# Edge messages of a graph layer: third MLP layer as two wide products, scalar weights scaled in PSUM, vector attributes held in a PSUM bank

### What is the reference?

```python
x = _layernorm(x + lstm_layer(x, edge_index))
# second layer: node_feats = x
s, v = s @ W_up_s * inv, einsum('nui,uw->nwi', v, W_up_v) * inv
h = silu(edge_feats @ A1 + b1)                 # 8 -> 64
h = silu(h @ A2 + b2)                          # 64 -> 64
w0, w1, w2, w3 = split(h @ A3, 4, axis=1)      # 64 -> 4 x 32
ss, vs = s[sender], v[sender]
y_s, y_v = edge_attrs[:, :1], edge_attrs[:, 1:4]
out_s0 = ss * y_s * w0
out_s3 = einsum('eui,ei->eu', vs, y_v) / R3 * w3
out_v1 = ss[:, :, None] * y_v[:, None, :] * w1[:, :, None]
out_v2 = vs * y_s[:, :, None] * w2[:, :, None]
mji = concatenate([out_s0, out_s3, out_v1, out_v2], axis=1)    # 256 per edge
message = segment_sum(mji, receiver, num_segments=num_nodes) / 10.0
x = _layernorm(x + message @ W_out)
```

### What does the change do?

The third MLP layer of a half group was 4 products of 64 channels by 128 columns; it is now 2 products over all 128 channels with a block-diagonal weight of 256 columns, each giving two tiles, and the edge features are laid out on the host to match. ScalarE made 16 products per half group (w0, w1, w2, w3 with their attributes) into two further PSUM banks; it now makes 4, scaling w0 and w2 by the scalar attribute where they lie. The vector attributes of 64 tiles are copied into a PSUM bank by ScalarE (as is the row of slot numbers that the selections compare with), and VectorE multiplies with them itself. VectorE works on whole half groups: six operations instead of three per pair and one reduction. The weights take three banks in rotation instead of two.

```diff
-        a3 = sb("a3", [P, P])
+        a3 = sb("a3", [P, 2 * P])
...
@@ -625,21 +626,22 @@
         h1 = sb("h1", [P, 2, 512])
         h2 = sb("h2", [P, 2, 512])
         sender = sb("sender", [P, 4, HALF, P])
-        msg = sb("msg", [P, 2, HALF, 8, MUL])
-        side = sb("side", [P, 2, HALF, 3, MUL])
+        msg = sb("msg", [P, 2, HALF, 10, MUL])
+        along = sb("along", [P, 2, HALF, 3, MUL])
         select = sb("select", [P, 2, HALF, P])
         wrap = sb("wrap", [P, EDGE_TILES])
 
-        e_rel, e_turn = sem("e_rel"), sem("e_turn")
+        e_turn = sem("e_turn")
         e_feats = [sem("e_feats0"), sem("e_feats1")]
         e_gather = [sem(f"e_gather{i}") for i in range(4)]
         e_p1, e_h1, e_p2, e_h2, e_w, e_scaled = (sem(n) for n in ("e_p1", "e_h1", "e_p2", "e_h2", "e_w", "e_scaled"))
         e_sel, e_msg, e_half, e_acc = (sem(n) for n in ("e_sel", "e_msg", "e_half", "e_acc"))
-        e_side, e_free, e_next = (sem(n) for n in ("e_side", "e_free", "e_next"))
-        e_sems = [e_rel, e_turn, *e_feats, *e_gather, e_p1, e_h1, e_p2, e_h2, e_w, e_scaled,
-                  e_sel, e_msg, e_half, e_acc, e_side, e_free, e_next]
-        mlp_bank, weight_bank, scaled_bank, acc_bank = banks[0], banks[1:3], banks[3:5], banks[5:7]
-        slot_bank = banks[7][:, 0:P].rearrange("p (j n) -> p j n", j=1)
+        e_plain, e_sum, e_side, e_next = (sem(n) for n in ("e_plain", "e_sum", "e_side", "e_next"))
+        e_sems = [e_turn, *e_feats, *e_gather, e_p1, e_h1, e_p2, e_h2, e_w, e_scaled,
+                  e_sel, e_msg, e_half, e_acc, e_plain, e_sum, e_side, e_next]
+        mlp_bank, weight_bank, side_bank, acc_bank = banks[0], banks[1:4], banks[4:6], banks[6:8]
+        side = [bank[:, 0:3 * SUPER].rearrange("p (k n) -> p k n", k=3) for bank in side_bank]
+        place = [bank[:, 3 * SUPER:3 * SUPER + P] for bank in side_bank]
 
         rounds = nc.values_load(rounds_word[0:1, 0:1], min_val=1, max_val=ROUNDS)
 
@@ -689,13 +691,12 @@
                         g, half = divmod(hg, 2)
                         if half == 0:
                             pe.wait_ge(e_h2, g + 1)
-                        if hg >= 2:
-                            pe.wait_ge(e_scaled, 2 * (hg - 1))
-                        for j in range(HALF):
-                            channels = slice(64 * half, 64 * half + 64)
-                            last = pe.matmul(weight_bank[hg % 2][:, j * P:(j + 1) * P],
-                                             h2[channels, g % 2, j * P:(j + 1) * P],
-                                             a3[channels, :], start=True, stop=True)
+                        if hg >= 3:
+                            pe.wait_ge(e_msg, hg - 2)
+                        for j in range(2):
+                            block = 2 * half + j
+                            last = pe.matmul(weight_bank[hg % 3][:, 2 * j * P:2 * (j + 1) * P],
+                                             h2[:, g % 2, block * P:(block + 1) * P], a3[:], start=True, stop=True)
                         last.then_inc(e_w, 1)
 
                     def sum_receivers(hg):
@@ -707,7 +708,7 @@
                             if tile in FIRST and i >= 2:
                                 pe.wait_ge(e_acc, i - 1)
                             last = pe.matmul(acc_bank[i % 2][:, 0:MSG], select[:, hg % 2, j, :],
-                                             msg[:, hg % 2, j].rearrange("p k u -> p (k u)"),
+                                             msg[:, hg % 2, j, 0:8, :].rearrange("p k u -> p (k u)"),
                                              start=(tile in FIRST), stop=(tile in LAST))
                         last.then_inc(e_half, 1)
 
@@ -741,65 +742,72 @@
                             act_e.wait_ge(e_w, 2 * (g - 1))
                         act_e.activation(h2[:, g % 2, :], mlp_bank[:], ACT.Silu, bias=b12[:, 1:2]).then_inc(e_h2, 1)
 
-                    def by_attributes(pair):
-                        hg, i = divmod(pair, 2)
-                        w = weight_bank[hg % 2][:].rearrange("p (j v r u) -> p j v r u", j=HALF, v=2, r=2)
-                        wy = scaled_bank[i][:].rearrange("p (j v k u) -> p j v k u", j=2, v=2, k=4)
+                    def by_scalar_attr(hg):
+                        w = weight_bank[hg % 3][:].rearrange("p (j v r u) -> p j v r u", j=HALF, v=2, r=2)
                         act_e.wait_ge(e_w, hg + 1)
-                        if pair >= 2:
-                            act_e.wait_ge(e_free, pair - 1)
-                        for j in range(2):
-                            tile = hg * HALF + 2 * i + j
-                            for k in range(4):
-                                last = act_e.activation(wy[:, j, :, k, :], w[:, 2 * i + j, :, min(k, 1), :], ACT.Copy,
-                                                        scale=attr[:, k, tile:tile + 1])
+                        for j in range(HALF):
+                            tile = hg * HALF + j
+                            last = act_e.activation(w[:, j, :, 0, :], w[:, j, :, 0, :], ACT.Copy,
+                                                    scale=attr[:, 0, tile:tile + 1])
                         last.then_inc(e_scaled, 1)
 
+                    def load_side(s):
+                        if s >= NSUPER:
+                            return
+                        if s < 2:
+                            act_e.activation(place[s], iota[:], ACT.Copy)
+                        else:
+                            act_e.wait_ge(e_msg, (s - 1) * SUPER // HALF)
+                        act_e.activation(side[s % 2], attr[:, 1:4, s * SUPER:(s + 1) * SUPER], ACT.Copy).then_inc(e_side, 1)
+
+                    load_side(0)
                     for g in range(2):
                         silu1(g)
                         silu2(g)
+                    load_side(1)
                     for g in range(NGROUP):
-                        by_attributes(4 * g)
-                        by_attributes(4 * g + 1)
+                        by_scalar_attr(2 * g)
                         silu1(g + 2)
-                        by_attributes(4 * g + 2)
-                        by_attributes(4 * g + 3)
+                        by_scalar_attr(2 * g + 1)
                         silu2(g + 2)
+                        s, b = divmod(g, SUPER // GROUP)
+                        if s and b == 2:
+                            load_side(s + 1)
 
                 @block.vector
                 def _(dve):
-                    dve.tensor_copy(slot_bank[:, 0], iota[:]).then_inc(e_rel, 1)
-                    dve.wait_ge(e_rel, 1)
-
                     def selections(hg):
                         if hg >= NHALF:
                             return
+                        s = hg * HALF // SUPER
+                        dve.wait_ge(e_side, s + 1)
                         if hg >= 2:
                             dve.wait_ge(e_half, hg - 1)
-                        dve.tensor_tensor(select[:, hg % 2], slot_bank.to_broadcast([P, HALF, P]),
+                        dve.tensor_tensor(select[:, hg % 2],
+                                          place[s % 2].rearrange("p (j n) -> p j n", j=1).to_broadcast([P, HALF, P]),
                                           rel[:, hg * HALF:(hg + 1) * HALF].rearrange("p (j n) -> p j n", n=1)
                                           .to_broadcast([P, HALF, P]), ALU.is_equal).then_inc(e_sel, 1)
 
-                    def products(pair):
-                        hg, i = divmod(pair, 2)
-                        tiles = slice(2 * i, 2 * i + 2)
-                        m, along = msg[:, hg % 2, tiles], side[:, hg % 2, tiles]
-                        row = sender[:, hg % 4, tiles].rearrange("p j (k u) -> p j k u", k=4)
-                        wy = scaled_bank[i][:].rearrange("p (j v k u) -> p j v k u", j=2, v=2, k=4)
-                        dve.wait_ge(e_scaled, pair + 1)
-                        dve.tensor_tensor(along, row[:, :, 1:4, :], wy[:, :, 1, 1:4, :], ALU.mult).then_inc(e_side, 1)
-                        dve.tensor_tensor(m[:, :, 0:4], row[:, :, 0:1, :].to_broadcast([P, 2, 4, MUL]), wy[:, :, 0],
+                    def messages(hg):
+                        s, first = divmod(hg * HALF, SUPER)
+                        y = (side[s % 2][:, :, first:first + HALF].rearrange("p k (j n) -> p j k n", n=1)
+                             .to_broadcast([P, HALF, 3, MUL]))
+                        m, part = msg[:, hg % 2], along[:, hg % 2]
+                        w = weight_bank[hg % 3][:].rearrange("p (j k u) -> p j k u", j=HALF, k=4)
+                        row = sender[:, hg % 4].rearrange("p j (k u) -> p j k u", k=4)
+                        dve.wait_ge(e_gather[hg % 4], 16 * HALF * (hg // 4 + 1))
+                        dve.tensor_tensor(part, row[:, :, 1:4, :], y, ALU.mult)
+                        dve.wait_ge(e_scaled, hg + 1)
+                        dve.tensor_tensor(m[:, :, 0:9:8, :], row[:, :, 0:1, :].to_broadcast([P, HALF, 2, MUL]), w[:, :, 0:2],
```

(26 more changed lines are left out.)

### What did one profiled run look like?

The page is one execution under the profiler, slowest core; times in us unless marked ns, Lnnn a source line. Parts: engine busy times, 40 slices in busy tenths (PEclk is TensorE's granted clock), DMA queues, the critical chain, the costliest instruction groups (busy, mean ns, idle before and its releaser), DMA issues. The chain is left out here.

```text
span 2739.9 us, 33130 instructions
## 1 busy us (share of the span) xinstructions
PE 2140.5 (78%) x10250; PEld 1629.6 (59%) x10250; DVE 1697.9 (62%) x3806; ACT 1517.5 (55%) x4753; POOL 1588.1 (58%) x1672
## 2 busy tenths in 40 slices
PE   6488888888888888888787777777777777777776
PEld 4466777677677677767555545545554555545555
DVE  5456666666666666666646656655665666665667
ACT  3445555554555555555556666666665665665662
POOL 1666666666666666665266666655656556565550
PEclk8689999999999999999878898888988888888889
DMA  8666666666566566665211111111111111111111
GB/s 304 201 187 192 203 198 176 178 177 181 170 182 179 172 174 177 179 178 154 59 45 47 47 45 47 46 44 43 49 46 43 44 45 46 46 48 41 42 39 48
DMA packets 121052, 309.62 MB, mean 113 GB/s; under 512 B 29058, under 2 KB 42604, under 8 KB 120876
## 3 DMA queue, kind: packets, MB, share of 16 engines
q0 software_dynamic: 93264, 273.00, 35.6%
q1 hardware_dynamic: 27612, 34.51, 3.7%
HBM read 288.14 MB, written 19.26 MB: 112 GB/s over the span
## 5 line engine op out<-in xcount | busy, mean ns | idle before, releaser
L662 POOL DMA_INDIRECT sender<-table,src_index x832 | 786.9, 946 | 551.5 <-issue 291.1
L367 POOL DMA_INDIRECT shared<-gates,seq_index x833 | 790.3, 949 | 497.0 <-issue 222.0
L754 ACT ACTIVATE bank<-bank,attr 128x64 f32<-128x64 f32 x3328 | 701.6, 359 | 3.7 <-DVE msg L793 2.2
L390 PE MATMUL bank<-ident,shared 128*128 128x128 f32 x3332 | 497.1, 294 | 230.9 <-DVE h_lo L465 164.9
L443 ACT ACTIVATE bank<-bank,bias 128x512 f32<-128x512 f32 (+1 forms) x663 | 399.1, 634 | 480.2 <-PE bank L402 340.4
L709 PE MATMUL bank<-msg,select 128*128 128x256 f32 x1664 | 524.3, 462 | 127.5 <-issue 72.6
L390 PEld LDWEIGHTS bank<-ident,shared 128*128 128x128 f32 x3332 | 423.5, 152 | 324.6 <-DVE h_lo L465 201.6
L709 PEld LDWEIGHTS bank<-msg,select 128*128 128x128 f32 x1664 | 351.1, 226 | 239.0 <-issue 124.1
L696 PEld LDWEIGHTS bank<-a,h 64*128 64x128 f32 x1664 | 231.2, 212 | 324.1 <-issue 228.7
L790 DVE TENSOR_TENSOR side<-sender,bank 128x192 f32<-128x192 f32 x416 | 146.6, 352 | 401.6 <-ACT bank L754 250.5
L489 DVE TENSOR_TENSOR shared<-bank,shared 128x512 f32<-128x512 f32 (+1 forms) x208 | 136.5, 656 | 400.8 <-ACT shared L443 264.1
(11 more groups left out here) (88 smaller groups left out, 2261.3 us busy)
## 6 DMA issues: line engine op xcount, KB each, us to landing
shared<-gates,seq_index POOLq DMA_INDIRECT x833
sender<-table,src_index POOLq DMA_INDIRECT x832
gates<-shared SPq DMA_DIRECT2D x49, 256.0 KB, 4.0
feats<-attr_in SPq DMA_DIRECT2D x13, 256.0 KB
x<-x_nodes_in SPq DMA_DIRECT2D x12, 256.0 KB
table<-up SPq DMA_DIRECT2D x12, 256.0 KB, 2.3
out<-x SPq DMA_DIRECT2D x12, 256.0 KB
shared<-x_t_in SPq DMA_DIRECT2D x3, 704.0 KB, 9.5
```

Of the source, the lines that this page charges most:

```text
L367: pool.indirect_dma_start(out=rows[:, k % SLOTS, j, :], out_offset=None, in_=t["gates"], in_offset=bass.IndirectOffsetOnAxis(ap=seq_index[ ...
L390: last = pe.matmul(bank[:, j * P:(j + 1) * P], rows[:, k % SLOTS, j, cols], ident[:], is_transpose=True, start=(j == 0), stop=False, skip_ ...
L662: pool.indirect_dma_start(out=sender[:, hg % 4, j, :], out_offset=None, in_=t["table"], in_offset=bass.IndirectOffsetOnAxis(ap=src_index[: ...
L754: last = act_e.activation(wy[:, j, :, k, :], w[:, 2 * i + j, :, min(k, 1), :], ACT.Copy, scale=attr[:, k, tile:tile + 1])
```

### How long did it take before?

| | us |
|---|---|
| median of 3 runs | 2736.47 (2732.53 to 2761.2) |
| profiled execution, its own time | 2741.73 |
| span of its trace | 2739.9 |
| PE busy | 2140.5 (78%) |
| DVE busy | 1697.9 (62%) |
| ACT busy | 1517.5 (55%) |
| POOL busy | 1588.1 (58%) |

### What was expected?

The loop between engines, with ScalarE in it, was taken to bound the edge stage, then gather issue at 5.0 us. With jitter 5.2 us: (6.27 - 5.2) x 208 = 223 us saved, 2736 - 223 = 2513; predicted 2515 us, range 2475 to 2600.

### Faster or slower?

New time over old: 1.0193, so slower.

The changed kernel takes 2793.85 us (median of 10 runs, 2775.68 to 2808.47) against 2738.6 us of the kernel before, run beside it (10 runs): a ratio of 1.0193, 95% interval 1.0156 to 1.0229. It is 2% slower where 8% faster was forecast. Ratios with an interval are worked out from the single runs with the slow ones left out, so they can differ a little from the quotient of two medians.

The account below looks back on a forecast made before the run.

Parts of the forecast that it names:

- ScalarE's stream of instructions runs dry.: Edge stage: ScalarE's 157.3 + 141.3 us of 1,200 standing "remote" is a dry instruction stream; should fall to about a third.
- The next limit is the gather issue, 5.0 us per half group.: Gather issue on POOL: 946 ns plus 0.305 us is 1.25 us, 5.0 us per half group, the next limit.
- Removal of 2.5 us of ScalarE work: Edge stage: 12 of 16 ScalarE products go, at 0.21 us each 2.5 us per half group, in the loop.
- TensorE level, VectorE 4.1 us: Third layer on TensorE stays level (1.30 to 1.26 us per half group); VectorE gets 0.3 us more, so 4.1 us.
- The strongest way to the other side: VectorE and receiver sums in series at TensorE's low clock: 4.1 + 2.5 us per half group, about 2,800 us; slower 0.05.

### Why was the prediction wrong?

The forecast was 2515 us, from 5.2 us for a half group (4 tiles, 4 gathers) in place of 6.27; the kernel took 2793.85 us, 1.9% more than before (1.0156 to 1.0229), at 6.56 us for a half group.

**The main cause** is that GpSimd's 832 software gathers, issued back to back 1.25 us apart, hold back TensorE's completions: ScalarE and VectorE see finished products microseconds late, in bouts (10.2 us in the timeline of the changed kernel, with waits of up to 16.3 us), and the messages, and with them the next gathers, stop until the bout is over. The profile calls such a wait "remote": it found no instruction that had just ended and could have released it. With the gathers left out the changed kernel took 2310.44 us where the kernel before, on that chip, took 2814.2; a half group took 3.96 us instead of 6.56, and 7.4 us of late waits were left of 908 in 1,200 us. With plain transfers of the same bytes in their place it took 2270.56 us, without a late wait. With the gathers spaced 1.55 us apart by a memset no completion was late either. The removed ScalarE work was not what bounded the stage.

**"ScalarE's stream of instructions runs dry."** This reading of the 298.6 us of remote waits was the step that failed first. With the gathers spaced 1.55 us apart by a memset, the same ScalarE instructions ran with no remote wait at all in 1,200 us. The waits were for TensorE's completions. The forecast had them fall to a third, since ScalarE had fewer instructions; they rose from 298.6 to 546.6 us on ScalarE and from 77.8 to 361.0 us on VectorE's selections. The trace of before held the sign, in a row of its waits:
```profile
DVE select L779 <- remote: 77.8, 43, 7.4
```
VectorE had such waits as well, and in these places both engines wait for TensorE. In that trace 272 of 479 semaphore updates by TensorE came over 1 us after the modelled end of their matmul.

**"The next limit is the gather issue, 5.0 us per half group."** The 946 + 305 ns are what GpSimd takes to issue a gather, and were right as that (944 + 286 ns after). They are not the rate at which the stage can take gathers. Over 400 us the mean spacing was 1.64 us, and slowing the issue to 1.39 us by a memset made the kernel 4.3% faster (2696.19 against 2818.44 us on one chip), with a gather every 1.50 us on average. At 1.55 us the gathers set the pace without disturbing TensorE, and the kernel took 2744.44 us, 0.9972 of before. So the best pace that any run with software gathers reached is 1.50 us a gather, 6.0 us a half group, not 5.0. The gain left by that, (6.27 - 6.0) x 208 = 56 us, is the 2.1% that the kernel paced at 1.39 us saved.

**Removal of 2.5 us of ScalarE work.** Right in size: 250.59 us of busy time in 400 became 90.50, and VectorE's wait for ScalarE's products fell from 213.6 to 50.3 us in 1,200. It gave nothing, for the late completions took more than that: remote waits of the silus and selections rose from 376 to 908 us.

**TensorE level, VectorE 4.1 us.** Right, a little high: the third layer costs 1.18 us against 1.30 before, VectorE 3.94 us. Neither bounded the stage. Halving the passes of the receiver sums took TensorE's busy time from 256 to 192 us in 400 and left the time at 2804.72 us in one run, 0.997 of the kernel before.

**The strongest way to the other side** was VectorE and the receiver sums in series, 6.6 us a half group and 2,800 us. The number came, but by luck: the series did not. In the changed kernel's own trace a half group outside the bouts takes about 4.3 us, and without gathers the same loop takes 3.96 us with VectorE 99% busy.

**Why slower, and not the same.** This part is read from the traces and is not isolated. The sign goes with the spacing of the gathers: back to back the change costs 1.9% to 2.4% (1.0193 and 1.0239), while with both kernels paced at 1.39 us it saves about 1.8% (0.9787 of before against 0.9963), an estimate, as the two paced kernels ran at different times, where the kernel before took 2752.4 and 2808.77 us. One reading is that a loop that is faster between bouts gives GpSimd longer uninterrupted runs: 766 gathers with 79 stops for messages before, 736 with 54 stops after, thus 9.7 and 13.6 gathers a run, and the bouts grew with them (longest 9.4 and 16.3 us). But the kernel paced at 1.39 us had 35 gathers a run (801 with 23 stops) and bouts of at most 13.9 us, so the length of the runs alone does not set them. Part of the slowdown may be the wide third layer: with that product alone narrow again the ratio to before was 1.0039 (1.0009 to 1.0069), but at a time when the kernel before took 2814.2 us and the changed kernel was not run. The same pace in the kernel before changed it by 0.4% (0.9926 to 1.0001), though a gain was expected, and its remote waits were 542 us after 376, so the picture is not complete: there ScalarE's products also stand in the loop (201.0 us of VectorE's waits). What in a software gather holds TensorE's completions, its issue on GpSimd, its descriptors or its scattered rows, was not separated.

### What carries over to other kernels?

When a wait is "remote" on one core, find out which semaphore it is and when its setter's work ended; if that was microseconds earlier, the wait is not for that engine's work, and shortening the work of the loop may give nothing: here 2.5 us less of ScalarE in each half group did not. Before a gain is computed against the issue time of software gathers, leave the gathers out once, or replace them by plain transfers: here that showed a loop of 3.96 us inside a stage of 6.5. If they must stay, try spacing them evenly, and measure it: a memset of 165 ns ahead of each made this kernel 4.3% faster, and the kernel before by at most 0.7%.

### What did the runs show of the hardware?

- TensorE's completions reach other engines long after their matmuls' records end (up to 12.7 us by the records of semaphore updates, 203 of 443 over 1 us), several at once, while software gathers run 1.25 us apart. VectorE's and ScalarE's do not (13 ns at most). With gathers 1.39 us apart TensorE's still come late, at 1.55 us none does (15 ns at most), and with plain transfers at 71 GB/s no wait is "remote".
- In the changed kernel the gaps between TensorE's semaphore updates often stand at multiples of about 0.70 us (2.8, 4.2, 5.6, 7.0, 8.4), twice that being 1.40 us, and 105 of the 203 late updates come 2.8 to 3.0 us after the end of the last gather. A queue that serves a gather in about 1.4 us would fit the gaps and the spacing at which the bouts vanish, between 1.39 and 1.55 us; that is a reading, not shown. The 2.8 to 3.0 us is no constant: with the receiver sums in one pass, 88 of 182 late updates come 3.5 to 3.7 us after it.
- The LSTM stage, with 833 gathers of its own, has such waits too: ScalarE's gate activations wait "remote" for 99.7 us of 1,250 in the changed kernel.
- TensorE's mean granted clock from 1600 to 2000 us was 0.81 of full in the changed kernel (TensorE busy 256 us of 400), 0.77 with the receiver sums in one pass (192 us), 0.91 with gathers at 1.55 us (276 us) and 1.00 without gathers (370 us).
- VectorE operations with both inputs in SBUF slow a gather's issue: with the vector attributes in SBUF, gathers that overlapped such an operation took 1153 ns on average, the others 944 ns.
- The kernel before took 2738.6, 2752.4, 2808.77 and 2814.2 us in four series of runs, 2.8% apart, more than the change is worth. The second and third bear the same chip's number, so it is not the chip alone.
